# A state-space scan on eight cores: the C product of 17 steps made by GpSimd

## The edit

For 17 of the 96 steps (`POOL_C`) VectorE leaves the C product out and GpSimd makes it, in place in the state ring, three steps later in its own order, behind the dBx of step g + 3. The C row for it comes from DRAM: the `bc` tensor there now holds the C rows too, and SyncE broadcasts the row into one SBUF tile `csb` (two broadcasts), once the product before has used that tile. TensorE makes no replication for these steps; its identity sum waits for GpSimd's product in place of VectorE's.

```diff
--- before.py
+++ after.py
@@ -65,6 +65,7 @@
 C_AT = {34: 0, 35: 1}
 CAST64_AT, CAST96_AT, SUB_AT = 39, 41, {39: 0, 41: 1}
 OUT_AT = {50: 0, 51: 1, 52: 2, 53: 3}
+POOL_C = [13, 16, 25, 28, 31, 34, 37, 49, 58, 61, 72, 75, 78, 81, 84, 87, 90]
 
 
 HD = 16
@@ -160,6 +161,7 @@
         brep = sb("m_brep", [P, R_RING, L])
         dBx = sb("m_dBx", [P, B_RING, L])
         hst = sb("m_hst", [P, H_RING, L])
+        csb = sb("m_csb", [P, L])
         y = zs
 
         w_in = hst[0:CR, 0:2, :].rearrange("c a l -> c (a l)")[:, 0:BR * 2 * DI].rearrange("c (b o) -> c b o", b=BR)
@@ -253,6 +255,8 @@
         scan_done = sem("m_scan_done")
         crep_mm = sem("m_crep_mm")
         hC_done = sem("m_hC_done")
+        csb_in = sem("m_csb_in")
+        hC_pool = sem("m_hC_pool")
         sum_mm = sem("m_sum_mm")
         skip_mm = sem("m_skip_mm")
         z_mm = sem("m_z_mm")
@@ -291,6 +295,9 @@
         def z_bank(u):
             return spare[0] if u == 1 else work[:, :]
 
+        def dve_products(g):
+            return g - len([m for m in POOL_C if m < g])
+
         @block.sync
         def _(sp):
             sp.dma_start(xs[:, :], d["x"]).then_inc(x_in, 16)
@@ -320,7 +327,7 @@
                 i, s, t, _ = place(g)
                 if g == t * TILES * NS:
                     sp.wait_ge(bcs_done, 2 * t + 2)
-                    sp.dma_start(d["bc"][t], bcs[0:BC, :]).then_inc(bc_out[t], 16)
+                    sp.dma_start(d["bc"][t], bcs[0:2 * BC, :]).then_inc(bc_out[t], 16)
                     sp.wait_ge(bc_out[t], 16)
                 if g == R_RING:
                     sp.wait_ge(first_dBx, 1)
@@ -329,6 +336,14 @@
                 for q in range(2):
                     sp.dma_start(brep[LO * q:LO * q + LO, g % R_RING, :],
                                  d["bc"][t, q * NS + s].partition_broadcast(LO)).then_inc(brep_in[g % R_RING], 16)
+                if g - 3 in POOL_C:
+                    n = POOL_C.index(g - 3)
+                    _, s, t, _ = place(g - 3)
+                    if n:
+                        sp.wait_ge(hC_pool, n)
+                    for q in range(2):
+                        sp.dma_start(csb[LO * q:LO * q + LO, :],
+                                     d["bc"][t, BC + q * NS + s].partition_broadcast(LO)).then_inc(csb_in, 16)
 
             sp.wait_ge(dBx_done, STEPS - 1)
             sp.dma_start(inv_i, d["inv_flip"].partition_broadcast(P)).then_inc(inv_in, 16)
@@ -440,12 +455,14 @@
 
             def replicate(g):
 
+                if g in POOL_C:
+                    return
                 _, s, t, _ = place(g)
                 if s == 0:
                     pe.wait_ge(ccast_done, 2 * (t + 1))
                     pe.wait_ge(pick_done, 1)
                 if g:
-                    pe.wait_ge(hC_done, g)
+                    pe.wait_ge(hC_done, dve_products(g))
                 for h in range(2):
                     mm = pe.matmul(half(crep, h), pick[:, s, :, :].rearrange("p i m -> p (i m)"), half(cpart[:, t, :], h),
                                    start=True, stop=True)
@@ -459,7 +476,10 @@
                         pe.wait_ge(gated, i)
                     else:
                         pe.wait_ge(rest_done, 3)
-                pe.wait_ge(hC_done, g + 1)
+                if g in POOL_C:
+                    pe.wait_ge(hC_pool, POOL_C.index(g) + 1)
+                else:
+                    pe.wait_ge(hC_done, dve_products(g + 1))
                 for h in range(2):
                     mm = pe.matmul(half(acc, h), ident[:, :], half(hst[:, g % H_RING, :], h), start=s == 0, stop=s == NS - 1)
                 mm.then_inc(sum_mm, 1)
@@ -833,6 +853,12 @@
                     pool.wait_ge(scan_done, g - B_RING + 1)
                 pool.tensor_tensor(dBx[:, g % B_RING, :], dtx[:, i % DTX_RING, :], brep[:, g % R_RING, :], ALU.mult).then_inc(dBx_done, 1)
                 beside(g)
+                if g - 3 in POOL_C:
+                    n = POOL_C.index(g - 3)
+                    pool.wait_ge(csb_in, 32 * (n + 1))
+                    pool.wait_ge(scan_done, g - 2)
+                    h = hst[:, (g - 3) % H_RING, :]
+                    pool.tensor_tensor(h, h, csb[:, :], ALU.mult).then_inc(hC_pool, 1)
 
 
             pool.wait_ge(feat_out, 16 * (KT // 2))
@@ -929,8 +955,10 @@
             dve.tensor_tensor(cres[:, :], crep[:, :], cpart[:, 0, :], ALU.subtract).then_inc(csub_done, 1)
 
             def times_c(g):
+                if g in POOL_C:
+                    return
                 dve.wait_ge(scan_done, g + 1)
-                dve.wait_ge(crep_mm, g + 1)
+                dve.wait_ge(crep_mm, dve_products(g + 1))
                 h = hst[:, g % H_RING, :]
                 dve.tensor_tensor(h, h, crep[:, :], ALU.mult).then_inc(hC_done, 1)
 
@@ -1865,7 +1893,7 @@
     d["out"] = nc.dram_tensor("out", [C, HALF], F32, kind="ExternalOutput").ap()
     d["tok"] = nc.dram_tensor("tok", [L, C], F32).ap()
     d["feat"] = nc.dram_tensor("feat", [L, C], F32).ap()
-    d["bc"] = nc.dram_tensor("bc", [TURNS, BC, L], F32).ap()
+    d["bc"] = nc.dram_tensor("bc", [TURNS, 2 * BC, L], F32).ap()
     build(nc, d)
```

## What the kernel has to compute

```python
def step(s, inp):                                   # s: [batch, 192, 16]
    xt, dtt, bt, ct = inp
    dA = jnp.exp(dtt[:, :, None] * A)
    s = s * dA + (dtt * xt)[:, :, None] * bt[:, None, :]
    return (s, jnp.einsum('bds,bs->bd', s, ct))
...
y = ys.transpose(1, 0, 2) + xh * dsk
y = y * jax.nn.silu(z)
return jnp.einsum('bld,cd->blc', y, opw)
...
x = x + L0(gn(x))       # the Mamba layer, gated by a sigmoid
x = x + L1(gn(x))       # plain attention
x = x + L2(gn(x))       # neighbourhood attention
x = x + L3(gn(x))       # neighbourhood attention
```

## Where the time went without the edit

| | us |
|---|---|
| time before, median of 3 runs (range) | 622.43 (621.06 to 624.06) |
| the profiled execution, its own time | 628.3 |
| its span, slowest core | 626.5 |
| spans of the eight cores | 610.8 to 626.5 |
| TensorE busy, in the span | 523.2 (84%) |
| VectorE busy | 446.0 (71%) |
| GpSimd busy | 337.9 (54%) |
| ScalarE busy | 287.2 (46%) |
| DMA, mean over the span | 98 GB/s |

### One profiled run, no edit

The page is one execution under the profiler, slowest core; times in us unless marked ns, Lnnn a source line. Parts: engine busy times, 40 slices in busy tenths (PEclk is TensorE's granted clock), DMA queues, the critical chain, the costliest instruction groups (busy, mean ns, idle before and its releaser), DMA issues. The chain is left out here.

```text
span 626.5 us, 7022 instructions; the slowest of 8 cores (610.8 to 626.5 us)
## 1 busy us (share of the span) xinstructions
PE 523.2 (84%) x2450; PEld 276.3 (44%) x2450; DVE 446.0 (71%) x446; ACT 287.2 (46%) x565; POOL 337.9 (54%) x221
## 2 busy tenths in 40 slices
PE   4992788989978975699967775767989999999996
PEld 3430233333323431255323322322856776987794
DVE  1654968899979797978968999999525434653562
ACT  1552576354464554344654434343113542675264
POOL 2167638979976489859876998662041006000300
PEclk9996697999998998979968999999999999799888
DMA  8438532482584234733762487550015000000000
GB/s 190 118 60 189 153 101 62 127 210 73 157 211 103 67 104 137 183 88 101 160 177 67 100 207 190 130 146 33 14 39 200 12 2 1 2 2 1 2 2 14
DMA packets 22211, 61.59 MB, mean 98 GB/s; under 512 B 7104, under 2 KB 7936, under 8 KB 21920
## 3 DMA queue, kind: packets, MB, share of 16 engines
q1 hardware_dynamic: 21408, 59.97, 37.0%
q0 software_dynamic: 768, 1.18, 1.1%
HBM read 59.89 MB, written 1.25 MB: 98 GB/s over the span
## 5 line engine op out<-in xcount | busy, mean ns | idle before, releaser
L834 POOL TENSOR_TENSOR m_dBx<-m_dtx,m_brep 128x1024 f32<-128x1024 f32 x95 | 223.9, 2366 | 44.8 <-DVE m_hst L962 17.9
L464 PE MATMUL m_acc<-m_hst,ident 128*128 128x512 f32 x384 | 193.2, 629 | 0.0
L663 ACT ACTIVATE m_dA<-m_dt,m_aneg 128x512 f32<-128x512 f32 x192 | 125.3, 686 | 132.8 <-DVE m_hst L955 87.2
L955 DVE TENSOR_TENSOR_SCAN m_hst<-m_dA,m_dBx 128x1024 f32<-128x1024 f32 x64 | 146.2, 2284 | 14.9 <-ACT m_dA L663 12.4
L935 DVE TENSOR_TENSOR m_hst<-m_hst,m_crep 128x1024 f32<-128x1024 f32 x96 | 115.3, 1201 | 16.7 <-PE m_crep L450 16.7
L450 PE MATMUL m_crep<-m_cpart,m_pick 128*128 128x512 bf16 x192 | 61.4, 403 | 67.6 <-DVE m_hst L935 61.0
L464 PEld LDWEIGHTS m_acc<-m_hst,ident 128*128 128x128 f32 x384 | 77.5, 202 | 66.3 <-issue 52.4
L450 PEld LDWEIGHTS m_crep<-m_cpart,m_pick 128*128 128x128 bf16 x192 | 12.5, 98 | 142.1 <-DVE m_hst L935 106.1
L1485 POOL COPY t_xw<-t_xnp 97x100 f32<-97x100 f32 (+2 forms) x66 | 15.5, 291 | 101.4 <-DVE t_xnp L1600 101.4
L962 DVE TENSOR_TENSOR_SCAN m_hst<-m_dA,m_hst,m_dBx 128x512 f32<-128x512 f32 x32 | 41.0, 1283 | 14.7 <-ACT m_dA L663 13.7
L958 DVE TENSOR_TENSOR_SCAN m_hst<-m_dA,m_dBx 128x512 f32<-128x512 f32 x32 | 39.0, 1218 | 2.1 <-POOL m_dBx L834 2.1
(11 more groups left out here) (268 smaller groups left out, 722.1 us busy)
## 6 DMA issues: line engine op xcount, KB each, us to landing
m_brep<-bc SPq DMA_DIRECT2D x192, 256.0 KB
t_table<-in_table SPq DMA_DIRECT2D x1, 1526.0 KB, 7.7
m_cw<-in_convw SPq DMA_DIRECT2D x2, 672.0 KB, 8.3
t_table<-in_table SPq DMA_DIRECT2D x1, 1045.5 KB, 9.9
m_hst<-in_w_in SPq DMA_DIRECT2D x1, 672.0 KB, 6.0
m_wout<-in_wout SPq DMA_DIRECT2D x1, 576.0 KB, 11.2
m_brep<-in_inv_flip SPq DMA_DIRECT2D x1, 512.0 KB, 3.4
t_wqkv<-in_wqkv SPq DMA_DIRECT2D x1, 504.0 KB, 4.6
```

Of the source, the lines that this page charges most:

```text
L464: mm = pe.matmul(half(acc, h), ident[:, :], half(hst[:, g % H_RING, :], h), start=s == 0, stop=s == NS - 1)
L663: nc.scalar.activation(dA_half(q), half(dt[:, i % DT_RING, :], h), ACT.Exp, scale=aneg[:, t, j, s:s + 1]).then_inc(dA_done, 1)
L834: pool.tensor_tensor(dBx[:, g % B_RING, :], dtx[:, i % DTX_RING, :], brep[:, g % R_RING, :], ALU.mult).then_inc(dBx_done, 1)
L955: dve.tensor_tensor_scan(out, dA[:, a * HALF:(b + 1) * HALF], inp, 0.0, ALU.mult, ALU.add).then_inc(scan_done, 1)
```

## A guess before measuring

VectorE was taken to set the pace of the 96-step scan loop. From 622.4 us, 5 for skipped products and 3 for skipped replications came off and 3 for GpSimd's added work went on: 617.4, predicted as 617.5 us, range 609 to 625.

## On the chip

The kernel now needs 1.5% more time.

| | us |
|---|---|
| the kernel before, beside it | 623.24 (621.06 to 624.54) |
| the changed kernel, median of 4 runs | 631.50 (629.61 to 633.89) |
| ratio to the kernel before, 95% interval | 1.0149 (1.0100 to 1.0197) |
| spans of the eight cores before, after | 610.8 to 626.5, 618.4 to 630.0 |

The changed kernel is slower by about 8 us. The ratios of this document are those of the mean times of the executions outside the chip's slower state, and so differ a little from the quotients of the medians. The page of the changed kernel, slowest core: busy us and mean ns, then idle time before the group and what ended most of it. The product with the C row of VectorE is L963, that of GpSimd L861, the identity sum L484, the replication L467, the decay L683, dBx L854.

A forecast was written before the change was run, and what follows sets the result against it.

The forecast's parts named there:

- the price of GpSimd's lateness: In the scan loop, lead lost before a softplus block and late B or C rows were to add about 3 us.
- GpSimd's load with VectorE's over three steps: In the scan loop, GpSimd was to need 9.4 us against VectorE's about 10, so only part of its work shows.
- the strongest way to the other side: After softplus blocks, late GpSimd products hold TensorE's sum and next replication, stalling VectorE: about 628 us; slower given 0.19.
- Its own stalls: At GpSimd's late products, VectorE was to stall about 2 us at five of them and 1 us at others.
- 622.4 − 8: The 622.4 us starting time less the forecast gains of 5 us (skipped products) and 3 us (skipped replications).
- A skipped product: On VectorE before a whole scan, each of 17 was to give about 0.3 us of its 1.20, 5 us in all.
- the skipped replications: On TensorE, 17 fewer were to return about 3 us of VectorE's 14.3 us wait for the replicated row.

## Looking back

### Why the prediction was wrong

The prediction was 617.5 us in a range of 609 to 625, a gain of 5 us; measured were 631.5 us against 623.2, a loss of 8 us.

**The main cause.** TensorE works through its orders one by one. At four of the 17 products of GpSimd (steps 13, 25, 58 and 61) it reached the identity sum 1.8 to 4.3 us before the product was made, and stood there, with other work and the replication of the next C row behind the sum, and VectorE waits for what lies behind. From scan 16 to 17 and from 28 to 29 VectorE waits for the replicated row. From 61 to 62 the wait reaches it through ScalarE, whose decay comes behind the copy of a projection. From 65 to 66 it waits for the accumulator that the gate of a finished tile reads, and the sums before that run at the lower clock. These four stretches lost 11.8 us. The products are late, 7 to 9 us after their scans, because GpSimd comes out of a block of softplus work with no lead and makes three dBx ahead of the product; but five other products are about as late and cost little, since TensorE gets to their sums later or VectorE doesn't need at once what lies behind (TensorE stood 3.3 us at one of them, and VectorE lost 0.5 us). With the four products back on VectorE the kernel took 622.6 us. With all 17 still on GpSimd and just three of the sums moved behind the next replication, it took 622.7 us. And with no product moved, but four sums waiting for a useless product of GpSimd's, it took 631.9 us, against 624.4 us without the waits (6 us more by the ratios to the kernel before beside each, 1.0117 and 1.0021).

**The step that failed** is the price of GpSimd's lateness: "only part shows: the lead lost before a block and late B or C rows, about 3 us". The sum compared GpSimd's load with VectorE's over three steps (9.4 us against about 10), which is a rate; what counts is when the single product ends and when its reader gets to it. In the loop VectorE's wait for dBx did not grow (4.2 us before and after, mean of the cores), and GpSimd's wait for the B rows fell from 12.3 to 6.2 us. So neither the lead nor the DMA, which the sum charged, was the cost. The prediction knew that the lead is near zero after a block, and named the right chain (late product, sum, next replication, VectorE) only as the strongest way to the other side, with 628 us; it spread the stalls as about 2 us at five products and 1 us at the others. In place of the 3 us the runs showed 11.8 us: 1.9 to 3.8 us in each of four stretches, and nearly nothing at the other products. Its own stalls don't give its 628 us either: 5 × 2 + 12 × 1 = 22 us on top of 622.4 − 8 are 636 us. That the kernel ended near 628 is no sign that the stalls were sized rightly.

**What was not foreseen: the clock.** In a stretch of 4.2 us in which TensorE did nothing the granted clock stayed 1.00, and in the 3.1 us after it was 0.59; a matmul of the sum took up to 1.06 us in place of 0.59. With TensorE's idle time filled by matmuls with zeros the kernel took 625.8 us, with every late product as late as before. Of the 11.8 us that the four stretches lost 5.3 came back: 1.6 of 3.3 us, 1.6 of 3.8, nothing of 2.7, and all of the 1.9 us from 65 to 66. So a little under half of that loss is the lower clock, and the rest the wait itself, as far as one filling shows. From 61 to 62 there was little to give back: on five of the eight cores the granted clock was 1.00 there without filling, and on the slowest core the sum that had waited took 1.98 us, filled or not. The Trainium skill, "TensorE: Matmul & The Clock Gate", section "What's actually happening", says that activity holds the clock at 2.4 GHz and an idle array falls to 1.2 GHz. By that rule the trace shows both levels (0.59 and 1.06 us for the same matmul), but the fall came 0.6 us after the work had begun again, not in the idle time.

**What held.** A skipped product is worth far less than its 1.20 us, since the next scan waits for a decay half that may start only when the scan before has ended. The size was put at about 0.3 us and is 0.17 us (a scan starts 3.14 us after the last, not 3.31), so 2.8 us in all and not 5. The estimate left out that the half takes longer to be ready than its 0.65 us share of the pair: the scan starts 0.85 us after the last one's end.

**What is not borne out.** For the skipped replications 3 us of VectorE's wait for the replicated row were forecast. That wait rose from 13.4 to 19.3 us (mean of the cores), since the late products added to it. With the four late products back on VectorE and 13 replications still skipped it was 12.0 us, and with GpSimd's products read by nobody and no replication skipped 11.1 us: no gain from skipping shows. About 3 us were won at a few other steps, and no run here traces them to it.

**What the move costs in place.** GpSimd's product took 2.35 us and VectorE's 1.20 us, a ratio of 1.96. The Trainium skill, "GPSIMD Engine Reference", section "4.1 Engine selection", gives about 2x for two inputs; the trace agrees.

**What stays open.** With the harm removed the change is worth little: 622.7 us against 624.6 us beside it, 0.9976 (0.9938 to 1.0013), no difference that these runs can tell from none. The rest of the span varied between 247 and 251 us from kernel to kernel, in code that no change touches. It follows the granted clock: over the 64 cores of the eight profiled executions the time behind the last scan goes from 181.4 us at a mean granted clock of 0.997 to 193.8 us at 0.922 (correlation −0.98). Why the clock differs there from core to core and from kernel to kernel is open.

### What to carry to other kernels

When work moves to a slower engine, compute when each result ends, not the engine's load: put each of them beside the point where its reader, an engine that works in order, reaches the wait, and list what lies behind that wait. Nine of the 17 products ended 7 to 9 us after their scans, and four of them carried the loss. A product that ended 8.8 us after its scan cost 3.8 us with its sum ahead of the matmul that VectorE, the pacing engine, needs, and nothing with the sum behind it. For one that ended 9.0 us after its scan the same move gave back half of 3.1 us. Move such a wait only where the reader stands at it; moving sixteen cost more than it gave (635.2 us), because an accumulator's last sum has a reader too. And on TensorE price a wait with the matmuls behind it at the lower clock, where the trace shows that the clock falls.

### What was not expected of the hardware

- The lower clock came after the wait, not in it: 1.00 over 4.2 us with no matmul, then 0.59 over the next 3.1 us; a wait of 2.40 us at the sum of step 25 was also followed by lower windows (0.73, then 0.64). But on the same core a wait of 2.59 us at the sum of step 58 was followed by matmuls at full speed (1.98 us for the four). The windows after the wait at step 25, where the row is wanted, from the changed kernel:

```profile
171.50:174.00 2.50, 2.50 (x5) 0.63 (x5) 1.97 (x2) 0.46 (x1) 2.50 (x2) 0.73 0.95 225
174.00:176.90 2.90, 2.90 (x10) 0.78 (x10) 0.00 (x0) 0.84 (x2) 2.90 (x2) 0.64 1.02 212
```

- GpSimd's multiply of a 128x1024 tile with itself took 1.90 us, with another tile 2.35 us.
- A subtract of VectorE on 64 partitions right at the start of the loop took anything from 1.22 to 8.09 us on the eight cores of one run of the kernel before (1.22 to 4.54 us after the change). On the five cores where it took 4.68 to 8.09 us GpSimd was making its first dBx at the same time; on two of the three where it took 1.22 us GpSimd was issuing the last of its gathers. It shifts the start of scan 1 from core to core, and so the loop is measured from there. Its cause was not tried.
